# A ViT tower on eight cores: the attention masks transferred as 80 rows in place of 71

**Profiler page.** One profiled execution on the slowest core, in us unless ns is written; L12 is line 12 of the kernel. 1 busy time (PEld: TensorE's weight loads), 2 busy tenths in 40 slices (PEclk: granted clock), 3 DMA queues, 4 the chain that ended last, 5 costly groups with the idle time before them and its releaser, 6 DMA issues.

```text
span 260.4 us, 4548 instructions; the slowest of 8 cores (256.8 to 260.4 us)
## 1 busy us (share of the span) xinstructions
PE 223.9 (86%) x1690; PEld 197.6 (76%) x1690; DVE 155.1 (60%) x369; ACT 125.9 (48%) x279; POOL 114.3 (44%) x157
## 2 busy tenths in 40 slices
PE   0967899899984669898889999949979999999994
PEld 0847758659961368696778999938979999999993
DVE  0043160129888845753964381596277899997574
ACT  1001137457159541913024992105766887685551
POOL 4175008050278621490540063161696888983000
PEclk9997799999999559999679995575879999999999
DMA  6999599500000000005000004100034442400001
GB/s 141 213 240 309 112 264 279 225 1 3 4 3 0 0 0 3 1 0 213 1 0 3 0 3 173 41 1 0 3 102 148 176 178 86 161 1 1 3 0 35
DMA packets 6677, 20.35 MB, mean 78 GB/s; under 512 B 1320, under 2 KB 3048, under 8 KB 6336
## 3 DMA queue, kind: packets, MB, share of 16 engines
q1 hardware_dynamic: 5840, 18.64, 22.8%
q0 software_dynamic: 384, 0.84, 2.0%
q10 hardware_dynamic: 432, 0.59, 0.9%
HBM read 19.84 MB, written 0.23 MB: 77 GB/s over the span
## 4 chain that ended last, share of the span: by engine, by line
PE 72%; DVE 11%; DMA 7%; ACT 3%; SPq 2%; issue 2%; POOL 1%; DVEq 0%; ACTq 0%; POOLq 0%
PE ps L782 13%; DMA w<-in_w_dram 7%; PE ps L524 6%; PE ps L680 6%; PE ps L525 5%; PE ps L791 3%; PE ps L528 3%; PE ps L529 3%; PE ps L796 3%; PE ps L792 3%; PE ps L795 3%; PE ps L793 3%; PE ps L612 3%; PE ps L741 2%; PE ps L717 2%; PE ps L600 2%
## 5 line engine op out<-in xcount | busy, mean ns | idle before, releaser
L1425 DVE TENSOR_TENSOR gl<-graw,gh 128x296 fp32r<-128x296 f32 x48 | 39.4, 821 | 9.6 <-ACT gh L1079 8.6
L447 POOL TENSOR_TENSOR e1l<-est,e1h 128x768 fp32r<-128x768 f32 x16 | 30.2, 1907 | 24.0 <-ACT e1h L985 23.9
L782 PE MATMUL ps<-xT,e1h 128*128 128x296 f32 x144 | 36.5, 318 | 0.0
L524 PE MATMUL ps<-xf,w 128*128 128x148 f32 x108 | 26.2, 328 | 4.2 <-DMA w<-in_w_dram 2.0
L1073 ACT ACTIVATE graw<-ps 128x296 f32<-128x296 f32 x48 | 20.1, 419 | 18.8 <-PE ps L782 18.7
L782 PE MATMUL ps<-xT,e1l 128*128 128x296 f32 x96 | 28.9, 311 | 0.0
L782 PEld LDWEIGHTS ps<-xT,e1h 128*128 128x128 f32 x144 | 26.7, 205 | 0.2 <-issue 0.2
L525 PE MATMUL ps<-xf,w 128*128 128x148 f32 x108 | 25.6, 324 | 0.0
L524 PEld LDWEIGHTS ps<-xf,w 128*128 128x128 f32 x108 | 20.0, 221 | 5.2 <-ACT xf L846 2.6
L379 POOL TENSOR_TENSOR vare<-mv,eps_ln 74x1 f32<-74x1 f32 x24 | 5.5, 229 | 40.6 <-DVE mv L1115 40.3
L1418 DVE TENSOR_TENSOR graw<-graw,ps 128x296 f32<-128x296 f32 x48 | 21.6, 452 | 2.7 <-PE ps L808 2.7
(11 more groups left out here) (194 smaller groups left out, 533.9 us busy)
## 6 DMA issues: line engine op xcount, KB each, us to landing
est<-in_moe_dram SPq DMA_DIRECT2D x8, 768.0 KB, 4.7
est<-in_moe_dram SPq DMA_DIRECT2D x8, 576.0 KB, 5.7
w<-in_w_dram SPq DMA_DIRECT2D x1, 1152.0 KB, 10.4
win_in<-in_win_dram SPq DMA_DIRECT2D x1, 1024.0 KB, 7.8
w<-in_w_dram SPq DMA_DIRECT2D x5, 192.0 KB, 9.1
xp<-in_x_dram SPq DMA_DIRECT2D x3, 296.0 KB, 6.9
wtok<-in_wtok_dram ACTq DMA_DIRECT2D x3, 192.0 KB, 5.9
wo<-in_wo_dram SPq DMA_DIRECT2D x1, 576.0 KB, 17.6
```

Of the source, the lines that this page charges most:

```text
L447: nc.gpsimd.tensor_tensor(e1l[:, c, :], raw, e1h[:, c, :].bitcast(F32), ALU.subtract).then_inc(W["el"], 1)
L524: nc.tensor.matmul(ps[:, bank, a:a + HALF], w[:, 0, c:c + 128], xf[:, 0, at], start=True, stop=False)
L782: mm = nc.tensor.matmul(ps[:, j % 4, 0:N], wt, xT[:, k, :], start=(n == 0), stop=(n == 4))
L1425: nc.vector.tensor_tensor(gl[:, j % 3, :], graw[:, j % RING, :], gh[:, j % 3, :].bitcast(F32), ALU.subtract).then_inc(X["gl"], 1)
```

**Starting point.**

| what | value |
|---|---|
| time, median of 3 runs (lowest to highest) | 262.26 us (261.76 to 262.26) |
| the profiled execution's own time | 262.23 us |
| its span on the slowest core (of 8: 256.8 to 260.4) | 260.4 us |
| busy TensorE / VectorE / ScalarE / GpSimd | 86% / 60% / 48% / 44% |
| share of the chain that ended last: TensorE / VectorE / DMA / ScalarE | 72% / 11% / 7% / 3% |
| mean granted TensorE clock, core 6 | 0.893 |
| DMA over the span | 20.35 MB, mean 78 GB/s |

**Reference program.**

```python
scores = jnp.einsum('bqhe,bkhe->bhqk', q, k) / math.sqrt(D_HEAD)
causal = jnp.tril(jnp.ones((s, s), dtype=bool))
scores = jnp.where(causal[None, None], scores, -jnp.inf)     # first attention
...
scores = jnp.einsum('bqhd,bkhd->bhqk', q, k) * jnp.float32(HD) ** (-0.5)   # third attention
```

**Modification.** The array `masks` is laid out with `MD` = 80 rows, the last nine of them zeros. The tile `mask_in` has 80 rows as well, and the DMA moves all of them. VectorE's two copies read the first `MK` = 71 rows, as before. The order of the DMAs, the sizes of the other tiles and all matmuls stay as they are.

```diff
 M0 = 32
 MK = M0 + S + IPT
+MD = 80
...
-        mask_in = put(r, "mask_in", [MK, 2 * R + HR], F32)
+        mask_in = put(r, "mask_in", [MD, 2 * R + HR], F32)
...
-                nc.vector.tensor_copy(query_rows[:, :, :], mask_in[:, 0:2 * R].rearrange("p (a r) -> p a r", a=2)
+                nc.vector.tensor_copy(query_rows[:, :, :], mask_in[0:MK, 0:2 * R].rearrange("p (a r) -> p a r", a=2)
                                       ).then_inc(C["masks"], 1)
-                nc.vector.tensor_copy(key_cols[:, :], mask_in[:, 2 * R:2 * R + HR]).then_inc(C["masks"], 1)
+                nc.vector.tensor_copy(key_cols[:, :], mask_in[0:MK, 2 * R:2 * R + HR]).then_inc(C["masks"], 1)
...
-    masks = np.concatenate([full[0], full[1], np.tile(cols, (1, 6))], axis=1)
+    masks = np.zeros((MD, 2 * R + HR), f)
+    masks[0:MK] = np.concatenate([full[0], full[1], np.tile(cols, (1, 6))], axis=1)
```

**After the run.** Run time went down by 0.65%.

| | before | after |
|---|---|---|
| time, median of 20 runs each, taken together | 262.49 us | 260.88 us |
| ratio, after to before | | 0.9935, 95% interval 0.9913 to 0.9956 |
| the profiled execution: time, span of the slowest core | 262.23, 260.4 us | 260.31, 258.5 us |
| the profiled execution: mean span of the eight cores | 258.7 us | 256.3 us |
| share of DMA in the chain that ended last (core 6 before, core 0 after) | 7% | 4% |

The kernel became faster by 0.65%, about 1.7 us, where 259.1 us (3.2 us less) was forecast. The lines of the kernel after are one higher than before (L524 is now L525).

The account below looks back on a forecast made before the run. TensorE was taken to set the end, the chain running from the loads into the first projection. Removing a 2.02 us wait and 1.67 us of low clock gives 3.7 us; keeping back 0.5 us makes 259.1 us, range 257.3 to 261.0.

Parts of the forecast that it names:

- the masks' copy went through one engine and held the third chunk of `w1`: Core 6: the mask copy falls on one DMA engine, delaying w1's third chunk; 80 rows remove 2.02 us wait.
- The forecast's estimate for one engine, 8.3 us: One of sixteen DMA engines, at 323 GB/s over all, takes about 8.3 us for the 168 KB mask copy.
- The signs from which one engine was read: Core 6: queue held 9.29 us at a tiny copy, and engines 0.54 busy during the last chunk, 0.99 before.
- The hold of SyncE's queue at a tiny copy: Queue held 9.29 us at a tiny copy, read as a sign that the mask copy uses one DMA engine.
- the engines were only 0.54 busy: While TensorE works on the last-arriving w1 chunk, DMA engines are 0.54 busy against 0.99 before: read as one-engine sign.
- the low clock behind the wait would go with it, 1.67 us: First projection, core 6: the 3.40 us at clock 0.51 behind the pause goes without the pause, worth 1.67 us.
- the sum kept back only 0.5 us for others: Of the 3.7 us expected gain, 0.5 us was held back for clock dips elsewhere.
- The forecast's own way to a slower kernel: Low clock moves behind the first projection, two further 1.67 us dips where TensorE runs earlier: 263.6 us; slower, chance 0.04.
- the gain is passed on to the end: Later pieces wait for TensorE, so nearly all of the 3.7 us reaches the kernel's end.
- the added bytes cost nothing: The extra mask rows, put at 11 KB, cost no time in the load.

**Why the prediction was right in the cause and too high in the gain.**

- **That the masks' copy went through one engine and held the third chunk of `w1`: right, and the main cause of the measured outcome.** With 80 rows the wait for that chunk, 1.66 us as a mean of the eight cores (2.02 us on the slowest one), was 0 on all eight. With 79 rows it was back on all eight and the time was that of the kernel before (ratio 1.0009, 0.9979 to 1.0039); with 113 rows it grew to 6.0 us, and the kernel was 2.2% slower than before; with 112 rows there was no wait, and the ratio was 0.9915. The DMA packets show the copy itself: with 71, 79 and 113 rows its packets go in single file on every core, for 10.8, 10.6 and 13.8 us as a mean, as on one engine (the packets do not name theirs); with 80 and 112 rows they overlap and take 4.0 and 4.4 us. The forecast's estimate for one engine, 8.3 us, was short: the single file of the 71 rows ran at 15.5 GB/s and not at 20. The forecast had drawn on the Trainium skill, "DMA: Bandwidth & Descriptors", section "Why a DMA increments its semaphore by 16 and not by 1": the largest number of engines up to 16 that divides the row count. The traces agree with it at its two ends, a prime number of rows and a multiple of 16; a count between, such as 72, was not run.
- **The signs from which one engine was read: of two, one holds in part and one does not.** The hold of SyncE's queue at a tiny copy, `quarter`, was 9.4 us before as a mean of the cores and still 5.0 us after, so something else holds the queue there too; what it is stays open. That the engines were only 0.54 busy from 27.3 us on core 6 is no sign of it: the last packet of the masks ended at 23.65 us, and from 20.0 to 24.4 us, while they passed, the share was 0.99.
- **That the low clock behind the wait would go with it, 1.67 us: the step that failed.** The stretches behind the wait did go: five cores had one before (they had waited 1.91 to 2.44 us), none after. But the sum kept back only 0.5 us for others, and those at the front of the same projection went from three to six. So over all cores there were eight stretches before and six after; at 1.67 us each that is 0.4 us per core, not 1.67. The term was right for core 6, the slowest one, from whose rows it was read, and mis-sized for the kernel: core 6 had two low stretches in this projection before and none after, and its scores start 5.3 us earlier (32.42 to 27.09 us), part of it luck: its second stretch, at the front, went as the idle time ahead of it was shorter in that execution (1.76 to 0.66 us). The projection became 2.36 us shorter as a mean (10.91 to 8.55 us): 1.66 us of wait, 0.42 us of clock, and some 0.3 us of starting again after the wait (core 4, which waited 1.56 us at full clock, took 9.16 us where 7.33 us is the least: 0.27 us more than its wait). On core 0, as slow as core 6 before, a stretch behind the wait gave way to one at the front of the same projection (0.51 from 20.5 to 24.0 us). The forecast's own way to a slower kernel, low stretches coming up elsewhere, thus happened in part, ahead of the wait's place and not behind the projection.
- **Where the new ones came from:** TensorE is also idle ahead of the projection, while the normalised rows come. After the change the six cores that were idle there for 1.5 to 2.8 us had the low stretch; the two with 0.66 us had none. It is not a strict rule: before, one core was idle there for 1.82 us and kept the full clock. With matmuls added to the changed kernel to fill that time, seven of eight cores ran the projection at full clock; the kernel as a whole did not get measurably faster by it (ratio 0.9929, beside 0.9935). So the wait was one of two idle times that a low clock followed, and taking away one left the other. The other was also longer in the execution after (2.0 us as a mean, 1.5 us before); whether the change did that or chance stays open. On core 0 it lasted until GpSimd had written `w` in two memsets of 2.04 us each (13.4 to 17.4 us) and only then worked on the normalisation, whose statistics had been there since 16.2 us; putting the memsets elsewhere was not run.
- **That the gain is passed on to the end: right for each core, not for the slowest of eight.** From the first scores to the end both kernels take 229 us as a mean. The mean span of a core fell from 258.0 us (11 executions) to 256.0 us (16), by 2.0 us, but the span of the slowest core, which is what is timed, from 260.3 to 258.8 us, by 1.5 us: the cores now lie farther apart (standard deviation 1.5 us before, 2.0 us after). The granted clock of a core differs from one execution to the next, and a lower one goes with a longer span: after the change, cores at 0.886 or below took 257.9 us as a mean, cores at 0.899 or above 254.6 us.
- **That the added bytes cost nothing: right, but their number was wrong.** Nine rows of 2368 B are 21 KB, not the 11 KB of the forecast. 112 rows move 76 KB more than 80 and gave 0.9915, beside 0.9935 with overlapping intervals.

**What to carry to other kernels.**

Look at the row count of every copy that stands in a queue ahead of something urgent: a prime count of rows sent 168 KB in single file here, for 10.8 us, and what paid for it was the next load in the queue, not the copy itself. Padding the array by nine rows cost less than it saved; the test is a count one row away, as 79 beside 80 and 113 beside 112. A clock term read on one core, the slowest one, is not a term of the kernel: count the low stretches on all cores, and ask which other idle time can bring each one back before taking it off the time.

**What was not expected of the hardware.**

The time won by filling TensorE's idle time early (0.9 us at the first scores) did not show at the end: the mean granted clock from 60 to 250 us was 0.854 in place of 0.865 in one profiled execution each. And with 113 rows, SyncE's queue was held for 7.3 to 9.2 us at the issue of the copy behind the masks, where 112 rows gave 0.4 to 1.6 us; so the long single-file copy delayed not only the bytes of the next load but also its issue.
